# A two-layer image network: sums of scan products in pairs, and diffusion units in one sequence

**Profiler page.** The page is one execution under the profiler, slowest core; times in us unless marked ns, Lnnn a source line. Parts: engine busy times, 40 slices in busy tenths (PEclk is TensorE's granted clock), DMA queues, the critical chain, the costliest instruction groups (busy, mean ns, idle before and its releaser), DMA issues. The chain is left out here.

```text
span 25271.3 us, 205982 instructions
## 1 busy us (share of the span) xinstructions
PE 22504.0 (89%) x59676; PEld 10406.6 (41%) x59676; DVE 22725.8 (90%) x19425; ACT 13720.7 (54%) x26650; POOL 18127.8 (72%) x9859
## 2 busy tenths in 40 slices
PE   4999999999999999999999999989889888988898
PEld 1444444444444444444444444433333333333333
DVE  7999999999899999998999999979989998998999
ACT  3666666666666666666666666643333333333433
POOL 3777777777777777777777777767767776776776
PEclk9999999999999999999999999999999999999999
DMA  4222222222222222222222222210000000000000
GB/s 145 80 78 80 80 78 80 80 80 79 79 80 80 79 79 80 80 79 78 80 80 78 78 80 80 78 45 27 29 27 29 27 28 28 27 30 27 29 27 27
DMA packets 474988, 1597.46 MB, mean 63 GB/s; under 512 B 37905, under 2 KB 237969, under 8 KB 338689
## 3 DMA queue, kind: packets, MB, share of 16 engines
q1 hardware_dynamic: 473856, 1584.29, 17.8%
HBM read 1445.74 MB, written 138.41 MB: 63 GB/s over the span
## 5 line engine op out<-in xcount | busy, mean ns | idle before, releaser
L518 POOL TENSOR_TENSOR hc<-hh,c_wide 128x1024 f32<-128x1024 f32 x4096 | 9647.4, 2359 | 3952.0 <-DVE hh L768 3950.5
L768 DVE TENSOR_TENSOR_SCAN hh<-dA_ps,hh 128x1024 f32<-128x1024 f32 x4096 | 9347.2, 2282 | 275.5 <-ACT dA_ps L563 275.5
L853 PE MATMUL y_ps<-hc,ident 128*128 128x512 f32 x16384 | 7885.5, 604 | 0.0
L563 ACT ACTIVATE dA_ps<-delta,decay 128x511 f32<-128x511 f32 x8192 | 5316.3, 681 | 1801.1 <-DVE hh L768 1796.3
L759 DVE TENSOR_TENSOR hh<-du,B_ps 128x1022 f32<-128x1022 f32 x4096 | 4925.9, 1203 | 737.0 <-PE B_ps L843 637.3
L853 PEld LDWEIGHTS y_ps<-hc,ident 128*128 128x128 f32 x16384 | 3166.3, 194 | 2994.4 <-issue 2690.1
L843 PE MATMUL B_ps<-bc,select 96*128 96x512 bf16 x4096 | 1593.9, 389 | 562.9 <-DVE hh L759 550.2
L1730 PE MATMUL work_b<-sn,taps 128*128 128x508 f32 (+2 forms) x4608 | 2003.4, 588 | 31.8 <-issue 31.8
L1730 PE MATMUL work_a<-sn,taps 128*128 128x508 f32 (+2 forms) x4608 | 2009.0, 589 | 15.1
L886 PE MATMUL G<-xi,conv_of 128*128 128x512 f32 x4096 | 1925.2, 592 | 3.0 <-ACT xs L607 2.3
L1501 POOL TENSOR_TENSOR q_mid<-q_mid,src 128x1024 f32<-128x1024 f32 x384 | 908.0, 2365 | 1395.0 <-DVE q_mid L1569 1395.0
(11 more groups left out here) (201 smaller groups left out, 34457.5 us busy)
## 6 DMA issues: line engine op xcount, KB each, us to landing
c_wide<-c_dram SPq DMA_DIRECT2D x1024, 1024.0 KB, 4.6
xh<-x_dram SPq DMA_DIRECT2D x240, 384.0 KB, 4.8
stat_x<-in_x SPq DMA_DIRECT2D x32, 2048.0 KB, 7.8
xt<-in_x SPq DMA_DIRECT2D x128, 512.0 KB, 5.8
xr<-in_x SPq DMA_DIRECT2D x128, 512.0 KB, 5.7
x_dram<-x SPq DMA_DIRECT2D x128, 512.0 KB, 6.7
xres<-x_dram SPq DMA_DIRECT2D x128, 512.0 KB, 5.4
out<-ot SPq DMA_DIRECT2D x128, 512.0 KB, 3.3
```

The costliest lines, as they stand in the source:

```text
L518: tt(hc[:, v % HC], hh[:, v % HH], c_wide[:, v // CG % 2, v % CG].unsqueeze(1).broadcast_to([P, MH, T]), ALU.mult).then_inc(hC_done.sem, 1)
L563: last = nc.scalar.activation(dA_ps[:, v % 2, k, 1:T], delta[:, t % 2, m, 1:T], ACT.Exp, scale=decay[:, m, n:n + 1])
L768: nc.vector.tensor_tensor_scan(states, dA_ps[:, v % 2].rearrange("p k t -> p (k t)"), states, 0.0, ALU.mult, ALU.add).then_inc(scan_done.s ...
L853: last = nc.tensor.matmul(y_ps[:, k], ident[:], hc[:, v % HC, k], start=(n == 0), stop=(n == N - 1))
```

**Starting point.**

| | before |
|---|---|
| time, median of 3 runs | 25,278.42 us (25,273.01 to 25,282.01) |
| time of the profiled execution | 25,273.13 us |
| span of the profiled execution | 25,271.3 us |
| TensorE matmuls (PE) busy | 22,504.0 us, 89% |
| VectorE (DVE) busy | 22,725.8 us, 90% |
| GpSimd (POOL) busy | 18,127.8 us, 72% |
| ScalarE (ACT) busy | 13,720.7 us, 54% |
| mean granted TensorE clock | 0.974 |

**Task.**

```python
def step(h, inp):                       # layer 0, over the tokens of a batch
    u_t, d_t, B_t, C_t = inp
    dA = jnp.exp(d_t[..., None] * A)
    h = dA * h + (d_t * u_t)[..., None] * B_t[:, None, :]
    y = jnp.einsum('bdn,bn->bd', h, C_t)
    return (h, y)
...
for _ in range(K):                      # layer 1, K = 5
    prev = h
    h = D * (c0 * h0 - 2.0 * E * h + cm_x * jnp.roll(h, 1, axis=2) + cp_x * jnp.roll(h, -1, axis=2)
             + cm_y * jnp.roll(h, 1, axis=3) + cp_y * jnp.roll(h, -1, axis=3))
    h = h + D * (2.0 * DT) * fsrc
    h0 = prev
...
x = x + _L0_conv_ref(_gn(x), ...)
x = x + _L1_conv_ref(_gn(x), ...)
```

**Modification.** In the scan layer the units 7, 9, 11, 15, 19 and 29 of each chunk are "paired": GpSimd adds the product of the unit before to theirs, in place, and TensorE adds the sum once; it makes no addition for the unit before. In the slots 1 and 17 of a chunk TensorE adds two units (the last of a half among them, one slot sooner than before) and in slots 2 and 18 none. In the diffusion layer one sequence of 128 units replaces the four batches: every unit but the last prepares the next, across batch ends too, the scale and shift of a batch are read where they are, and addresses are fixed in place of computed.

```diff
+    PAIRED = (7, 9, 11, 15, 19, 29)
...
+    def joins_next(v):
+        return v % NU + 1 in PAIRED
+
+    def wait_pair(eng, v):
+        t, s = v // NU, v % NU
+        eng.wait_ge(pair_summed.sem, t * len(PAIRED) + PAIRED.index(s) + 1)
...
         def make_hC(v):
...
-            wait_unit(pool, y_acc, v - HC)
+            if v >= HC and joins_next(v - HC):
+                wait_pair(pool, v - HC + 1)
+            else:
+                wait_unit(pool, y_acc, v - HC)
...
+        def sum_pair(v):
+            wait_unit(pool, hC_done, v)
+            tt(hc[:, v % HC], hc[:, v % HC], hc[:, (v - 1) % HC], ALU.add).then_inc(pair_summed.sem, 1)
...
                 make_hC(v)
+                if s in PAIRED:
+                    sum_pair(v)
...
         def add_y(v):
...
-            wait_unit(pe, hC_done, v)
+            if i in PAIRED:
+                wait_pair(pe, v)
+            else:
+                wait_unit(pe, hC_done, v)
...
-            last.then_inc(y_acc.sem, 1)
+            last.then_inc(y_acc.sem, 2 if i in PAIRED else 1)
...
-            y = v - 3
-            turn = y >= 0 and y < NG * NU
-            if turn and y % N:
-                add_y(y)
+            ahead = [v - 3, v - 2] if s % N == 1 else [] if s % N == 2 else [v - 3]
+            turns = [y for y in ahead if 0 <= y < NG * NU and not joins_next(y)]
+            for y in turns:
+                if y % N:
+                    add_y(y)
             stage(g, s)
-            if turn and y % N == 0:
-                add_y(y)
+            for y in turns:
+                if y % N == 0:
+                    add_y(y)
...
-    def batch(eng, prep, period, finish):
-        for b in range(B):
-            u0 = b * NR
-            prep(b, 0, u0, 0)
-            period(b, 0, u0, 0, finishes=False, prepares=True, ahead=True)
...
-            period(b, NR - 2, u0 + NR - 2, 0, finishes=True, prepares=True, ahead=False, bottom=True)
-            period(b, NR - 1, u0 + NR - 1, 1, finishes=True, prepares=False, ahead=False)
-            finish(b, NR - 1, u0 + NR - 1)
+    def place(u):
+        return u // NR, u % NR
+
+    def units(prep, period, finish):
+        prep(0, 0)
+        for u in range(B * NR):
+            period(u, u % 2, finishes=u > 0, prepares=u + 1 < B * NR, ahead=u + 2 < B * NR)
+        finish(B * NR - 1)
...
-            scale, bias = g2_now[:, 0:1], g2_now[:, 1:2]
+            scale, bias = g2_scale[:, b:b + 1], g2_shift[:, b:b + 1]
...
-            nc.scalar.copy(g2_now[:, 0:1], g2_scale[:, bass.ds(b, 1)])
-            nc.scalar.copy(g2_now[:, 1:2], g2_shift[:, bass.ds(b, 1)]).then_inc(batch_norm, 1)
-            act.wait_ge(batch_norm, b + 1)
...
-        def convolve(u, par, conv, first, end, top, bottom, after_out):
+        def convolve(u, par, conv, first, end):
+            b, r = place(u)
+            top, bottom = r == 0, r == NR - 1
...
-                    if after_out:
+                    if u >= 2:
                         wait(pe, ot_done, u - 2, 1)
```

More of the change, by code:

```diff
@@ L334, in mixer_layer @@
     hC_done = signal("hC_done", NU)
+    pair_summed = signal("pair_summed", len(PAIRED))
     y_acc = signal("y_acc", NU)
@@ L1068, in diffusion_layer @@
     root_bias = sb("root_bias", [P, 1])
-    g2_now = sb("g2_now", [P, 2])
     with (
@@ L1215, in diffusion_layer @@
     out_stored = signal("out_stored", 16)
-    batch_norm = ctx.enter_context(nc.semaphore("batch_norm"))
     sums_open = ctx.enter_context(nc.semaphore("sums_open"))
@@ L1247, in _, with load @@
             sp.sem_inc(s.sem, LEAD * s.per)
-        def load(b, r, u, top=False, bottom=False):
+        def load(u):
             wait(sp, hs_done, u - 1, 1)
-            if top:
+            b, r = place(u)
+            if r == 0:
                 sp.dma_start(xh[:, :, 1:], x1_rows[b, :, :, 0:ROWS + 1, :]).then_inc(xh_loaded.sem, 16)
                 sp.dma_start(xh[:, :, 0:1], x1_rows[b, :, :, 1:2, :]).then_inc(xh_loaded.sem, 16)
-            elif bottom:
+            elif r == NR - 1:
                 sp.dma_start(xh[:, :, 0:ROWS + 1], x1_rows[b, :, :, H - ROWS - 1:H, :]).then_inc(xh_loaded.sem, 16)
@@ L1259, in load, with load_residual, store, prep @@
                 for k in range(KC):
-                    sp.dma_start(xh[:, k], x1_rows[b, :, k, bass.ds(r * ROWS - 1, ROWS + 2), :]
+                    sp.dma_start(xh[:, k], x1_rows[b, :, k, r * ROWS - 1:r * ROWS + ROWS + 1, :]
                                  ).then_inc(xh_loaded.sem, 16)
-        def load_residual(b, r, u):
+        def load_residual(u):
             wait(sp, added, u - 1, 1)
[L1265 to L1271, removed]
+            b, r = place(u)
+            sp.dma_start(xres[:], x1_rows[b, :, :, r * ROWS:(r + 1) * ROWS, :]).then_inc(xres_loaded.sem, 16)
+        def store(u):
             wait(sp, ot_done, u, 1)
-            sp.dma_start(out_tok[b, bass.ds(r * M, M), :].rearrange("(q p) c -> p q c", p=P), ot[:]
+            b, r = place(u)
+            sp.dma_start(out_tok[b, r * M:(r + 1) * M, :].rearrange("(q p) c -> p q c", p=P), ot[:]
                          ).then_inc(out_stored.sem, 16)
-        def period(b, r, u, par, finishes, prepares, ahead, bottom=False, last_load=False):
+        def prep(u, par):
+            load(u)
+            load(u + 1)
+        def finish(u):
+            load_residual(u)
+            store(u)
+        def period(u, par, finishes, prepares, ahead):
             if ahead:
-                load(b, r + 2, u + 2, bottom=last_load)
+                load(u + 2)
             if finishes:
[L1280 to L1287, removed]
+                finish(u - 1)
+        units(prep, period, finish)
         wait(sp, out_stored, B * NR - 1, 16)
@@ L1291, in _, with norm @@
     def _(act):
-        def norm(b, u, par):
-            scale, bias = g2_now[:, 0:1], g2_now[:, 1:2]
+        def norm(u, par):
+            b, r = place(u)
+            scale, bias = g2_scale[:, b:b + 1], g2_shift[:, b:b + 1]
             def put(dst, columns):
@@ L1396, in finish_out, with prep @@
             last.then_inc(ot_done.sem, 1)
-        def prep(b, r, u, par):
-            if b == 0:
-                act.wait_ge(sums_open, 1)
-            nc.scalar.copy(g2_now[:, 0:1], g2_scale[:, bass.ds(b, 1)])
-            nc.scalar.copy(g2_now[:, 1:2], g2_shift[:, bass.ds(b, 1)]).then_inc(batch_norm, 1)
-            act.wait_ge(batch_norm, b + 1)
-            norm(b, u, par)
+        def prep(u, par):
+            act.wait_ge(sums_open, 1)
+            norm(u, par)
             squares(u)
@@ L1410, in prep, with finish, period @@
             flux_w(u)
-            norm(b, u + 1, 1 - par)
+            norm(u + 1, 1 - par)
             first_state(u, par)
-        def finish(b, r, u):
+        def finish(u):
             finish_relu(u)
             finish_out(u)
-        def period(b, r, u, par, finishes, prepares, ahead, bottom=False, last_load=False):
+        def period(u, par, finishes, prepares, ahead):
             if finishes:
@@ L1422, in period @@
             if ahead:
-                norm(b, u + 2, par)
+                norm(u + 2, par)
             seed(u, 1)
@@ L1435, in period @@
                 first_state(u + 1, 1 - par)
-        batch(act, prep, period, finish)
+        units(prep, period, finish)
     @block.gpsimd
@@ L1546, in period @@
                 later_source(v, other)
-        batch(pool, prep, period, finish)
+        units(prep, period, finish)
     @block.vector
@@ L1682, in period @@
                 add_up(u, it)
-        batch(dve, prep, period, finish)
+        units(prep, period, finish)
     @block.tensor
@@ L1758, in finish_T, with prep, finish, period @@
             last.then_inc(fo_T.sem, 1)
-        def prep(b, r, u, par):
-            wait(pe, ot_done, u - 1, 1)
-            convolve(u, par, 1, 0, 9 * KC, True, False, False)
+        def prep(u, par):
+            convolve(u, par, 1, 0, 9 * KC)
             shift(u)
-            convolve(u, par, 0, 0, 9 * KC, True, False, False)
+            convolve(u, par, 0, 0, 9 * KC)
             swirl(u)
-            convolve(u + 1, 1 - par, 1, 0, 9, False, False, False)
-        def finish(b, r, u):
+            convolve(u + 1, 1 - par, 1, 0, 9)
+        def finish(u):
             finish_T(u, u)
-        def period(b, r, u, par, finishes, prepares, ahead, bottom=False, last_load=False):
+        def period(u, par, finishes, prepares, ahead):
             v = u + 1
@@ L1775, in conv @@
                 if prepares:
-                    convolve(v, 1 - par, which, first, end, False, bottom, finishes)
+                    convolve(v, 1 - par, which, first, end)
             channel_terms(u, 0)
@@ L1791, in period @@
             if ahead:
-                convolve(u + 2, par, 1, 0, 9, False, last_load, False)
+                convolve(u + 2, par, 1, 0, 9)
         open_sums()
-        batch(pe, prep, period, finish)
+        units(prep, period, finish)
 def constants():
```

**Forecast.** VectorE was taken to set the scan layer's pace, idling only where B, y or the decay is late. From 25,278 us, 768 (scan) and 194 (diffusion seams) came off: 24,316, predicted as 24,320 us, range 24,020 to 24,720.

**After the run.** The kernel now needs 3.3% less time.

| | before | after |
|---|---|---|
| time, median | 25,277.82 us (25,273.01 to 25,282.01, 4 runs) | 24,451.6 us (24,441.86 to 24,456.59, 4 runs) |
| span of the profiled execution | 25,271.3 us | 24,446.0 us |
| first coefficients of the diffusion layer | 16,720.6 us | 16,099.3 us |
| from there to the end | 8,550.7 us | 8,346.7 us |

The change takes 826.2 us off, a ratio of 0.9673 (95% interval 0.9656 to 0.9689). The traces divide it: the scan layer ends 621.3 us earlier, and the diffusion layer is 204.0 us shorter.

The account below looks back on a forecast made before the run.

Parts of the forecast that it names:

- The seams: Diffusion layer, batch ends: each of three loses about 64.8 us, which one sequence through the batches saves, 194 us in all.
- GpSimd absorbs the sums: Scan layer: six sums, 14.1 us a chunk, mostly vanish in the around 30 us GpSimd idles waiting for the scan.
- The scan layer's 6 us a chunk: Scan layer: about 6 of VectorE's 12.0 us of waits a chunk come back, 768 us over 128 chunks.
- most of the y wait: Scan layer: adding each half's last units one slot earlier wins back most of VectorE's 4.8 us a chunk for y_ps.
- little of the decay's: Scan layer: little of VectorE's wait for ScalarE's decay, 69 us in 4,000 us, comes back.
- The hoped-for half of the B wait: Scan layer: about half of VectorE's 5.0 us a chunk of waiting for B_ps comes back.

**Why the prediction was right, and where its terms were off.**

The main cause: in the scan layer TensorE adds 26 sums a chunk to y in place of 32, as GpSimd adds six pairs beforehand, and VectorE had been waiting for TensorE. With the pairs alone, on top of the changed diffusion layer, the kernel took 24,570 us where it took 25,075 us without them: 505 of the 826 us. The one sequence through the batches gave 205 us, and the earlier addition of each half's last unit 111 us alone, 119 us on top of the pairs. The prediction had 24,320 us (24,020 to 24,720); 24,452 us is 132 us over its centre.

That the sum came so near is in part luck. The prediction aimed the earlier addition at VectorE's wait for y, 4.8 us a chunk, and expected the time freed by the pairs to give back about half of its wait for B, 2.5 us a chunk or 320 us in 128 chunks. Measured one at a time, the earlier addition brought 111 us and the pairs 505 us.

**The seams: right, a little small.** The prediction took 64.8 us for each of three batch ends, 194 us in all; measured 204 us in the traces and 205 us with the diffusion layer changed alone. It left out the unit behind a batch's start. In the kernel before, the first and second unit of the new batch lie 69.9 us apart and not 64.8, with a wait of VectorE of 3.95 us for GpSimd's rows of the next unit; in the changed kernel they lie 65.65 us apart. These lines of VectorE's timeline before show it, the first products of units 32, 33 and 34 with that wait between them:

```profile
18904.42 2.29 DVE L1569 TENSOR_TENSOR q_mid<-c_mid,state_ps 128x2048 f32<-128x2048 f32 x1
...
18914.18 3.03 DVE L1622 SCALAR_TENSOR_TENSOR sqy<-row_dif 128x1024 f32<-128x1024 f32 x1 [3.95 <-POOL row_dif L1450]
...
18974.34 2.29 DVE L1569 TENSOR_TENSOR q_mid<-c_mid,state_ps 128x2048 f32<-128x2048 f32 x1
...
19039.18 2.29 DVE L1569 TENSOR_TENSOR q_mid<-c_mid,state_ps 128x2048 f32<-128x2048 f32 x1
```

**GpSimd absorbs the sums: right.** The prediction said that most of GpSimd's 14.1 us of sums a chunk would vanish in its idle time of about 30 us. Without the sums, and TensorE's additions still left out, the kernel took 24,457 us, no less than with them; with the sums and all of TensorE's additions it took 24,966 us, as without sums (24,964 us). GpSimd was busy for 3,561 of 4,000 us in the changed kernel, and still off the path.

**The scan layer's 6 us a chunk: the term that was mis-sized, and its parts more than its sum.** Measured were 621 us, 4.9 us a chunk, for 768. VectorE waits in this layer for y, for B and for the decay, 12.0 us a chunk before. The prediction counted on getting back most of the y wait, about half of the B wait and little of the decay's. What the changed kernel shows is all of the y wait (4.8 us a chunk before, none after), next to nothing of the B wait (5.0 to 4.6 us) and a loss on the decay (2.2 to 2.7 us). For the changed kernel these are the waits of 4,000 us over 32.6 chunks, as 128 chunks take 15,699 us.

The step that failed was to take each wait of VectorE as a part that can be bought by itself. Both B and y come from one engine that works in a fixed order, and here moving one of its operations forward hardly brought it ahead. The next table has the means over the chunks 20 to 99 of the traces, in us a chunk (scan 2 is that of unit 2 of a chunk). Its middle columns are the kernels with the earlier addition alone (order alone) and with the pairs alone; all but the first have the changed diffusion layer.

| VectorE waits | before | order alone | pairs alone | after |
|---|---|---|---|---|
| for the decay, before scan 2 | 1.9 | 1.9 | 1.2 | 1.2 |
| for y, behind scan 2 | 2.8 | 0 | 2.5 | 0 |
| for B, behind scans 4 to 7 | 0.7 | 2.4 | 0.6 | 1.8 |
| for B, behind scans 9 to 11 | 1.6 | 1.6 | 0.8 | 0.8 |
| for y or B, behind scans 17 and 18 | 2.2 | 0.8 | 0.5 | 0 |
| for the decay, before scan 21 | 0 | 0.6 | 0 | 0 |
| for B, behind scan 21 | 1.8 | 2.4 | 1.8 | 1.6 |
| for the decay, before scan 27 | 0.3 | 0.3 | 0.3 | 1.4 |

The order alone takes away 4.2 us behind scans 2, 17 and 18, and 3.0 us come back behind scans 4 to 7 and at scan 21. Counted from a chunk's first scan, VectorE reaches scan 4 after 16.9 us in place of 19.8, but TensorE begins the B of unit 8 after 26.84 us in place of 27.69: only 0.85 us sooner, and by as much the chunk got shorter. The pairs take away work where TensorE is loaded, ahead of the waits behind scans 9 to 11, 17 and 18, and there the waits shrink. This is why the list of waits misled: the y wait's end in the changed kernel looked like the order's doing, and the order alone brought 111 us of 624.

The hoped-for half of the B wait had a second flaw. The largest single B wait, behind scan 21, is not made of additions to y. The kernel before, all engines, around it:

```profile
10115.87 0.76 ACT L675 ACTIVATE z2T<-G,ln_b,ln_g 128x512 f32<-128x512 f32 x1
...
10116.77 3.66 PE L895 MATMUL G<-xs,xp_w 128*112 128x512 f32 x8 [1.25 <-ACT z2T L675]
...
10120.27 0.38 PE L843 MATMUL B_ps<-bc,select 96*128 96x512 bf16 x1
...
10120.69 1.22 DVE L759 TENSOR_TENSOR hh<-du,B_ps 128x1022 f32<-128x1022 f32 x1 [1.82 <-PE B_ps L843]
```

And the changed kernel, the same place:

```profile
10110.33 0.76 ACT L696 ACTIVATE z2T<-G,ln_b,ln_g 128x512 f32<-128x512 f32 x1
...
10111.23 3.66 PE L919 MATMUL G<-xs,xp_w 128*112 128x512 f32 x8 [1.01 <-ACT z2T L696]
...
10114.72 0.38 PE L864 MATMUL B_ps<-bc,select 96*128 96x512 bf16 x1
...
10115.14 1.22 DVE L780 TENSOR_TENSOR hh<-du,B_ps 128x1022 f32<-128x1022 f32 x1 [1.58 <-PE B_ps L864]
```

TensorE stands until ScalarE has emptied G, then runs 3.66 us of projection in front of the next B. Leaving out additions hardly shortened that: this wait was 1.8 us a chunk before, 1.8 with the pairs alone and 1.6 in the changed kernel. With the pairs alone TensorE's additions to y took 6,387 us in place of 7,886, and about a third of what they were shorter by, 505 us, reached the end.

**The decay before scan 27: a loss that the prediction did not have.** This wait went from 0.26 to 1.41 us a chunk. In the changed kernel TensorE's granted clock falls between scans 23 and 26 in 73 of the 80 chunks, and the wait is 1.52 us on the mean there; in the 7 chunks where it does not fall, it is 0.26 us. Two neighbouring chunks show the way. In the first the granted clock is 1.00 from 8,047.7 to 8,052.8 us, in the second 0.50 from 8,169.0 to 8,175.7 us:

```profile
8049.48 1.12 PE L927 MATMUL G<-xd,dt_w 16*128 16x512 f32 x2
...
8050.86 0.67 ACT L661 ACTIVATE delta<-G,dt_b 128x512 f32<-128x512 f32 x1
...
8057.58 2.29 DVE L789 TENSOR_TENSOR_SCAN hh<-dA_ps,hh 128x1024 f32<-128x1024 f32 x1 [0.26 <-ACT dA_ps L584]
...
8170.19 2.07 PE L927 MATMUL G<-xd,dt_w 16*128 16x512 f32 x2
...
8172.30 0.69 ACT L661 ACTIVATE delta<-G,dt_b 128x512 f32<-128x512 f32 x1 [1.28 <-PE G L927]
...
8179.03 2.29 DVE L789 TENSOR_TENSOR_SCAN hh<-dA_ps,hh 128x1024 f32<-128x1024 f32 x1 [1.09 <-ACT dA_ps L584]
```

The additions to y ahead of it and this projection take longer, ScalarE waits 1.28 us for it, and the decay comes late. With the pairs alone the clock fell there in 4 of the 80 chunks, with a wait of 1.70 us in those and 0.26 us in the others; before and with the order alone in none. Why it falls there in most chunks when both parts are together stays open: TensorE stands 1.81 us for VectorE just ahead of this place in both chunks shown, and as long with the pairs alone.

The Trainium skill, in "Perfetto Trace Analysis", section "Identifying the Most-Contended Engine", says to take the engine with the highest occupancy as the bottleneck and to work on that first, and to judge TensorE by other measures than its matmul time. In this trace that is VectorE (3,611 of 4,000 us; TensorE's weight loads take 1,744), and its work was left as it was; what paid was time of the engine that VectorE waited for. The page's section "Optimization Strategy" then has one look for what ends the gaps on the busiest engine, and this trace agrees with that step: VectorE's 378 us of waits were the room; a chunk had 12.0 us of them and has 7.3 us now.

**What to carry to other kernels.**

When two waits of the pacing engine come from one in-order engine, price them together: here moving an operation forward in its order mostly shifted the wait to the next things that the engine makes, and taking work away from it where it was behind made the waits shorter. Such work may go to a slower engine that still has waiting time: here 2.36 us of GpSimd replaced 1.9 us of TensorE at no cost, up to a busy share of 89%. Where a wait grows that no term had, look at the granted clock chunk by chunk: here the place where it falls moved with the change. A pipeline that is drained and filled at an outer loop's border cost a whole period here and a slow first step behind it, and was worth running through.

**What the runs showed of the hardware.**

TensorE's clock falls early in a chunk, and the new order changed which work pays for it. In the kernel before TensorE stood for 3.09 us until ScalarE had made `xnT`, and the addition to y that VectorE waits for behind scan 2 came after that: its four instructions took 3.34 us, where those of the addition before took 1.88 us. The timeline of TensorE:

```profile
10041.11 0.66 PE L865 MATMUL G<-ident,gy 128*128 128x128 f32 x4 [3.09 <-ACT xnT L586]
10041.60 0.38 PE L843 MATMUL B_ps<-bc,select 96*128 96x512 bf16 x1
10041.82 3.34 PE L853 MATMUL y_ps<-hc,ident 128*128 128x512 f32 x4
```

The busy times of two stretches around it (PE, PEld, DVE, ACT, POOL; then the granted clock as a share of 2.4 GHz, the DMA share and GB/s) show 1.00 ahead and 0.50, the 1.2 GHz level, within it:

```profile
10030.00:10041.00 11.00, 8.02 (x24) 3.60 (x22) 8.69 (x7) 9.17 (x15) 7.53 (x5) 1.00 0.25 95
...
10042.20:10044.90 2.70, 2.70 (x4) 1.01 (x3) 0.48 (x1) 2.42 (x7) 2.14 (x1) 0.50 0.00 0
```

In the changed kernel all eight instructions of the last two additions run ahead of the pause, at full clock:

```profile
10155.00:10161.40 6.40, 6.40 (x19) 2.81 (x17) 5.83 (x4) 5.91 (x8) 5.06 (x3) 1.00 0.40 164
...
10164.90:10167.90 3.00, 3.00 (x5) 0.92 (x5) 3.00 (x4) 1.40 (x5) 3.00 (x2) 0.63 0.00 0
```

TensorE's own rows there, the additions and then the projection that now meets the lower clock (0.63 on the mean of the second stretch):

```profile
10157.83 3.60 PE L877 MATMUL y_ps<-hc,ident 128*128 128x512 f32 x8
...
10164.88 3.00 PE L898 MATMUL G<-xnT,in_w 128*128 128x512 f32 x4 [1.21 <-ACT xnT L607]
```

The Trainium skill, "TensorE: Matmul & The Clock Gate", section "What's actually happening", tells of the same two levels, 1.2 and 2.4 GHz, set by how busy TensorE has been; these rows agree. The pages of the runs have the size of the shift: with the order alone the additions to y took 7,665 us in place of 7,886, and this projection 1,185 us in place of 999 (709 ns an instruction for 611). It makes a part of the B waits behind scans 4 to 7, which come next. In the changed kernel the clock was lowered between scans 1 and 4 in 51 of the chunks 20 to 99, and these B waits come to 2.2 us a chunk there; they come to 1.2 us in the 29 chunks where it was not. No run changed the clock by itself.

GpSimd's 768 sums did not slow VectorE: the scan took 2,282 ns on the mean before and after, the product 1,203 and 1,202 ns. Both read one operand from PSUM. The Trainium skill, "SBUF — State Buffer", section "SBUF: two separate sides", says that a VectorE operation with two SBUF inputs and a GpSimd operation that reads SBUF shut each other out. No long VectorE operation of the scan layer's loop has two such inputs. The diffusion layer has some, and its trace agrees: before the change `den<-den,rec`, 128x1024, took 1,225 to 1,226 ns in the 4 units where GpSimd ran nothing beside it, and 2,268 ns at the median of the other 124.
